# Output products of a tile one step later, with their halves in plain order

## The chip, the cores and the metric

The kernel runs on one core of a Trainium2 chip. Its time is the device time of one execution in microseconds (us), as the median of several. The core has five engines with queues of their own: TensorE (PE) multiplies, VectorE (DVE), ScalarE (ACT) and GpSimd (POOL) work elementwise, and SyncE (SP) issues all DMAs of the main loop from one queue. They meet by semaphores.

## The reference

A cross-attention block: 4 batches of 2048 rows of 640 channels (20 heads of 32) attend to 73 text tokens and 4 image tokens.

```
q = heads(x @ W_q);  k_t, v_t = heads(text @ W_k), heads(text @ W_v)
probs_t = softmax(q k_t / sqrt(32));  text_out = probs_t v_t
qsem = l2norm(probs_t text);  sem = qsem . l2norm(ip)
fused = q k_ip / sqrt(32) + 0.5 sem
probs_ip = softmax(fused) * spatial_mask
out = (text_out + probs_ip v_ip) @ W_out + b_out + x
```

## The kernel before

A prologue (not touched) makes weights and context ready. The main loop takes the rows in 16 tiles of 512 rows, 4 per batch. A tile has 5 slots of 4 heads, a slot two pairs of 128-row blocks. All engines run through the same list of steps p, and a tile has 10 of them. The "offset" of a step is its place p modulo 10, or, for work that trails its tile, counted on from 10 steps before. The order is written out by hand: each engine has a loop over p (from FIRST to LAST) in which it does what is due in that step.

PE does in step p, in this order: the first products (scores) of pair p into ps_S (line 979); the pieces of the output that `out_at(p)` names into two banks, ps_O and ps_O2 (line 1003); the second products of pair p-2 into ps_U (line 1023), which need its transposed probabilities `pts` and DVE's `attn` of the step before; a half of the query products of a later slot (line 1037); where due, the transposes of x (line 1051) or of the image probabilities `pip` (line 1065).

DVE begins a step with the addition of an output half whose last piece ran in step p-1 (line 866: it reads the bank and adds it to `x_in`). Then come the maximum of the scores (line 874), the bias (881), parts of qT and xT (854), and behind the second products the long row of lines 903 to 959. ACT makes the exponentials (line 770) and their 16-bit copies `ph` (782); POOL makes the rest of `ph`, the low part (847). SP then transposes `ph` into `pts` (line 721).

The output of a tile is 8 halves (4 row blocks by 2 column halves), numbered 0 to 7. Half h goes to bank h % 2. Each half has three pieces of 6 matmuls. PE waits ahead of a half's first piece for the addition of the half before it in its bank (`o_added >= n - 1`). `OUT_AT` gives for each offset, from 5 to 14, the (half, piece) pairs; a tile's output runs while the next tile's steps 5 to 9 and the following one's 0 to 4 run.

SP issues in step p, in this order: at some steps the block matrices `kbd` (4 DMAs, line 676) and `xm` (2, line 684) of a new batch; `vw_sb` (692); the transpose `aT` of a slot's attention output (line 701, every odd step), which waits for the output halves of an earlier tile before it overwrites its buffer; the stores of the output (708) by `STORE_AT`; the load of a coming x tile (713) into a ring of 4; the transposes `pts` (721). PE waits for the x load at the first transpose of that tile (1051), for `pts` at line 1023.

Of the kernel before, what the change touches and what calls it, by code (L numbers as in the profile page):

```python
# [5 lines left out]
F32 = mybir.dt.float32  # L6
# [22 lines left out]
def xattn_kernel(nc, x, ctx_in, mask, W_q, W_k, W_v, W_kip, W_vip, W_out, b_out, out):  # L29
# [24 lines left out]
    with top:  # L54
# [32 lines left out]

        prologue(nc, top, locals())
        main_loop(nc, top, locals())


# [444 lines left out]
def main_loop(nc, top, g):  # L536

    P, B, S, C, T, T_ALL, CC = (g[k] for k in "P B S C T T_ALL CC".split())
    XW, COL_G, COL_ONE, COL_V, IPR, HALF, DH, SPLIT = (
        g[k] for k in "XW COL_G COL_ONE COL_V IPR HALF DH SPLIT".split())  # L540
    NI, SLOTS, GK, SCALE = (g[k] for k in "NI SLOTS GK SCALE".split())
# [3 lines left out]
    kt_d, x_d, vw_d, b_d, x, out = (g[k] for k in "kt_d x_d vw_d b_d x out".split())  # L545


    TILES, ALL_SLOTS, PAIRS = NI * B, SLOTS * B, 2 * SLOTS * B
    STEPS = 2 * CC
    OUTS = 2 * SUB  # L550
    X_RING, XT_RING, AT_RING, P_RING, SIP_RING, PH_RING, PT_RING = NI, 9, 10, 3, 3, 2, 2
# [10 lines left out]
    def sb(name, shape, dt):  # L562
        return top.enter_context(nc.sbuf_tensor(name, shape, dt))

    def sem(name):
        return top.enter_context(nc.semaphore(name))
# [3 lines left out]
    vw = sb("vw_sb", [IPR + 1, 2, C], F32R)  # L570
# [13 lines left out]
    at16 = [sb(f"at16_{i}", [P, 2, SUB, P], F16) for i in range(2)]  # L584
    aT = [sb(f"aT{r}", [P, 2 * SUB, P], F16) for r in range(AT_RING)]
# [10 lines left out]
    vw_loaded, cleared = sem("vw_loaded"), sem("cleared")  # L596
# [7 lines left out]
    at_hi, at_lo = sem("at_hi_done"), sem("at_lo_done")  # L604
    aT_loaded = [sem(f"aT_loaded{r}") for r in range(AT_RING)]
# [4 lines left out]
    o_ready, o_added = sem("o_ready"), sem("o_added")  # L610
# [3 lines left out]
    uo = ps_U2[:].rearrange("p (j w) -> p j w", j=2)[:, :, 0:HG * XW].rearrange("p j (h w) -> p j h w", h=HG)  # L614


    FIRST, LAST = -4, STEPS * (TILES + 1) + 7
    XT_AT = {-10: 0, -9: 1, -8: 2, -4: 3, -3: 4}
    OUT_AT = {5: ((0, 0), (0, 1)), 6: ((1, 0), (1, 1)), 7: ((0, 2), (1, 2)), 8: ((2, 0), (2, 1), (2, 2)),
              9: ((3, 0), (3, 1), (3, 2)), 10: ((4, 0), (4, 1)), 11: ((4, 2), (5, 0)), 12: ((5, 1), (5, 2)),  # L620
              13: ((6, 0), (6, 1), (6, 2)), 14: ((7, 0), (7, 1), (7, 2))}
    STORE_AT = {9: 0, 11: 1, 14: 2, 16: 3}
    IP_AT = 5

    def pair_of(p):
        return p if 0 <= p < PAIRS else None

    def slot_of(n):
        return n // 2 if n % 2 == 0 and 0 <= n // 2 < ALL_SLOTS else None
# [15 lines left out]

    def out_at(p):

        i, at = divmod(p - 5, STEPS)
        return [(i - 1, half, piece) for half, piece in OUT_AT[at + 5]] if 0 <= i - 1 < TILES else []

    def ip_at(p):

# [6 lines left out]
    def rows(dram, i):  # L659
        return dram[i // NI].rearrange("(i s p) c -> i p s c", s=SUB, p=P)[i % NI]  # L660

    with nc.Block() as block:
        @block.sync
        def _(sp):
            for p in range(FIRST, LAST):
                for b in range(B):
                    for c in range(CC):
                        if p == max(2 * SLOTS * b + 2 * c - 8, FIRST):

                            if b == 0 and c == 0:  # L670
                                sp.wait_ge(cleared, 3)
                            if b:
                                sp.wait_ge(s_ready, 2 * (SLOTS * b + c) - 8)
                            for h in range(HG):
                                r = slice(h * DH, (h + 1) * DH)
                                sp.dma_start(kbd[r, :, c, h * T_ALL:(h + 1) * T_ALL].bitcast(F32),
                                             kt_d[b, c].rearrange("k p t -> p k t")[r]).then_inc(kbd_loaded[c], 16)
                    for c in range(CC):
                        if p == max(2 * SLOTS * b + 2 * c - 6, FIRST):

                            if b:
                                sp.wait_ge(u_ready, 2 * (SLOTS * b + c) - 8)
                            for tile, n in enumerate(STACK):
                                sp.dma_start(xm[0:n, tile, c * HG:(c + 1) * HG, :],
                                             x_d[b, tile, 0:n, c * HG:(c + 1) * HG, :]).then_inc(xm_loaded[c], 16)
                    if p == 2 * SLOTS * b + 15:

                        if b:
                            sp.wait_ge(o_ready, NI * OUTS * b)
                        else:  # L690
                            sp.dma_start(vw[IPR:IPR + 1].bitcast(F32), b_d).then_inc(vw_loaded, 16)
                        sp.dma_start(vw[0:IPR].bitcast(F32), vw_d[b]).then_inc(vw_loaded, 16)

                m = slot_of(p - 5)
                if m is not None:

                    sp.wait_ge(at_hi, m + 1)
                    sp.wait_ge(at_lo, m + 1)
                    if m >= AT_RING:
                        sp.wait_ge(o_ready, OUTS * ((m - AT_RING) // CC + 1))  # L700
                    sp.dma_start_transpose(aT[m % AT_RING][:], at16[m % 2][:].rearrange("p k s c -> p (k s c)")
                                           ).then_inc(aT_loaded[m % AT_RING], 16)

                for i in range(TILES):
                    if p - STEPS * (i + 1) in STORE_AT:
                        q = STORE_AT[p - STEPS * (i + 1)]
                        sp.wait_ge(o_added, OUTS * i + 2 * q + 2)
                        sp.dma_start(rows(out, i)[:, q], x_in[i % X_RING][:, q, :]).then_inc(x_stored[i % X_RING], 16)
                for j in range(1, TILES):
                    if p == max(STEPS * j - 13, FIRST):  # L710
                        if j >= X_RING:
                            sp.wait_ge(x_stored[j % X_RING], 16 * SUB * (j // X_RING))
                        sp.dma_start(x_in[j % X_RING][:], rows(x, j)).then_inc(x_loaded[j % X_RING], 16)

                if pair_of(p) is not None:

                    sp.wait_ge(ph_ready, p + 1)
                    sp.wait_ge(pl_ready, 2 * (p + 1))
                    if p >= PT_RING:
                        sp.wait_ge(u_ready, p - PT_RING + 1)  # L720
                    sp.dma_start_transpose(pts[p % PT_RING][:].rearrange("p j k c -> p (j k) c"),
                                           ph[p % PH_RING][:].rearrange("p j h k c -> p (j h k c)")
                                           ).then_inc(pts_loaded[p % PT_RING], 16)
            for r in range(X_RING):
                sp.wait_ge(x_stored[r], 16 * SUB * B)

# [124 lines left out]
        def _(v):  # L851
# [8 lines left out]
            for p in range(FIRST, LAST):  # L860

                for i, half, piece in out_at(p - 1):
                    if piece == len(O_PIECES) - 1:
                        v.wait_ge(o_ready, OUTS * i + half + 1)
                        dst = x_in[i % X_RING][:, half // 2, (half % 2) * HALF:(half % 2 + 1) * HALF]
                        nc.vector.scalar_tensor_tensor(out=dst, in0=o_bank[half % 2][:, 0:HALF], scalar=inv_out, in1=dst,  # L866
                                                       op0=ALU.mult, op1=ALU.add).then_inc(o_added, 1)
# [222 lines left out]
```

## Time and profile before

| | |
|---|---|
| median of 3 runs | 1110.35 us (1110.32 to 1112.25) |
| the profiled execution | 1114.77 us |
| its span in the profile | 1112.9 us |
| mean granted clock of TensorE | 0.974 of full |
| PE, DVE, ACT, POOL busy | 92%, 76%, 61%, 52% |
| share of the DMA queue of SP | 76.6% of 16 engines' span |

Times in rows are microseconds from the span's start. The page gives busy time by engine, the waits view gives who waited for whom, the chain gives the work that ended last followed backward (so a piece in it was on the path), the timeline gives instructions in order of time, and the view of one tile (a buffer, here) gives how long its DMAs took from issue to landing. Granted clock 1.00 is 2.4 GHz of TensorE, 0.50 is 1.2 GHz.

### The profile page before, as it was taken

Reading aid. Unit: us, or ns where it says so; the run is one execution under the profiler, and the core shown is the slowest. Engines: PE = TensorE matmul, PEld = TensorE weight load, DVE = VectorE, ACT = ScalarE, POOL = GpSimd, SP = SyncE. Lnnn points to the kernel's source line nnn. Section 1 sums busy time; section 2 is a strip of 40 time slices with the busy share of each in tenths; the row PEclk is TensorE's granted clock in tenths of the full one; section 3 lists DMA queues with packets and bytes.
Section 4 is the critical chain, followed back from the end, with each engine's and each line's share of the span. In section 5 each row is a group of like instructions: output and inputs, shape, how many; then the busy total and the mean of one; then the engine's idle time right before and its main releaser. Section 6 shows DMA issues by size and latency. Waiting matters only on the chain.

```text
span 1112.9 us, 23936 instructions
## 1 busy us (share of the span) xinstructions
PE 1026.0 (92%) x7829; PEld 839.5 (75%) x7829; DVE 840.6 (76%) x2400; ACT 676.1 (61%) x1979; POOL 575.0 (52%) x1535
## 2 busy tenths in 40 slices
PE   6994587899999999999999999999999999999978
PEld 5872466778787878787887878787878787877856
DVE  3145277888888888888888888788878888887862
ACT  1134376766676666766766766676776676676630
POOL 0000255655565665656555656565656656655650
PEclk9798798999999999999999999999999999999989
DMA  9498556877869887968879778878698778877662
GB/s 292 137 210 184 133 112 143 150 161 148 184 130 194 177 166 137 195 136 155 164 159 194 150 161 163 179 138 185 128 199 164 174 146 177 144 143 139 136 115 81
DMA packets 465941, 177.63 MB, mean 160 GB/s; under 512 B 433417, under 2 KB 442917, under 8 KB 465817
## 3 DMA queue, kind: packets, MB, share of 16 engines
q1 hardware_dynamic: 465817, 176.10, 76.6%
q8 instruction: 63, 1.03, 0.4%
q14 instruction: 61, 0.50, 0.1%
HBM read 43.15 MB, written 28.05 MB: 64 GB/s over the span
## 4 chain that ended last, share of the span: by engine, by line
PE 72%; DVE 9%; DMA 4%; issue 2%; POOL 2%; ACT 1%; SPq 1%; DVEq 0%; POOLq 0%
PE ps_O L1003 27%; PE ps_Q L1037 21%; PE ps_U L1023 11%; PE ps_S L979 10%; DMA pts<-ph 3%; PE ps_M L1051 2%; DVE pr L917 1%; DVE n L929 1%; DVE f L933 1%; DVE x_in L866 1%; DVE attn L942 1%; PE ps_M L1065 1%; DVE f L949 1%; DMA x_in<-in_x_dram 1%; ACT pr L770 1%
## 5 line engine op out<-in xcount | busy, mean ns | idle before, releaser
L770 ACT ACTIVATE pr<-ps_S,bias 128x73 f32<-128x73 f32 x1280 | 288.7, 338 | 171.9 <-DVE bias L881 171.9
L847 POOL TENSOR_TENSOR ph<-pr,ph 128x440 f16<-128x440 f32 x320 | 228.2, 734 | 241.2 <-ACT ph L782 241.0
L1003 PE MATMUL ps_O<-wo_hi,aT 128*128 128x320 f16 x1280 | 295.5, 302 | 25.2 <-DVE x_in L866 25.2
L1037 PE MATMUL ps_Q<-xT,wq_hi 128*128 128x512 f32 x800 | 279.7, 415 | 6.2 <-DVE qT L854 6.1
L782 ACT ACTIVATE ph<-pr 128x584 f16<-128x584 f32 x320 | 204.2, 688 | 7.6 <-DMA pts<-ph 2.6
L1003 PE MATMUL ps_O<-wo_lo,aT 128*128 128x320 f16 x640 | 192.2, 300 | 0.0
L1003 PEld LDWEIGHTS ps_O<-wo_hi,aT 128*128 128x128 f16 x1280 | 125.4, 98 | 86.8 <-DVE x_in L866 29.5
L1023 PE MATMUL ps_U<-xm,pts 128*128 128x110 f16 (+1 forms) x2560 | 158.7, 214 | 17.3 <-DMA pts<-ph 16.9
L979 PE MATMUL ps_S<-kbd,qT 128*128 128x308 f32 x960 | 171.0, 314 | 1.1 <-ACT pr L770 1.0
L1037 PEld LDWEIGHTS ps_Q<-xT,wq_hi 128*128 128x128 f32 x800 | 145.9, 190 | 33.5 <-DVE qT L854 8.0
L874 DVE TENSOR_REDUCE smax<-ps_S 128x8 f32<-128x584 f32 x160 | 121.9, 762 | 62.0 <-PE ps_S L979 61.6
L1023 PEld LDWEIGHTS ps_U<-xm,pts 128*128 128x128 f16 (+1 forms) x2560 | 138.3, 99 | 35.0 <-DMA pts<-ph 17.0
L1037 PE MATMUL ps_Q<-xT,wq_lo 128*128 128x512 f32 x400 | 159.1, 398 | 0.0
L979 PEld LDWEIGHTS ps_S<-kbd,qT 128*128 128x128 f32 x960 | 145.4, 191 | 10.9 <-issue 4.8
L929 DVE TENSOR_REDUCE n<-pr 128x8 f32<-128x584 f32 x160 | 121.0, 756 | 0.0
L917 DVE TENSOR_TENSOR pr<-ps_U,pr 128x584 f32<-128x584 f32 x160 | 116.9, 731 | 0.0
L903 DVE COPY nd<-ps_U 128x40 f32<-128x40 f32 x160 | 31.3, 196 | 98.1 <-PE ps_U L1023 98.0
L804 POOL TENSOR_TENSOR yt<-y 128x16 f32<-128x16 f32 x240 | 51.5, 215 | 80.5 <-DVE y L959 67.7
L821 POOL TENSOR_TENSOR at<-attn,at 128x512 f16<-128x512 f32 x80 | 92.6, 1158 | 0.0
L1003 PE MATMUL ps_O<-vw_sb,pipT 81*128 81x320 f32 x384 | 91.7, 347 | 0.0
L1037 PEld LDWEIGHTS ps_Q<-xT,wq_lo 128*128 128x128 f32 x400 | 76.0, 190 | 14.5
L754 ACT ACTIVATE f<-f 128x64 f32<-128x64 f32 x80 | 20.5, 256 | 107.3 <-DVE f L949 107.3
(163 smaller groups left out, 1380.1 us busy)
## 6 DMA issues: line engine op xcount, KB each, us to landing
x_in<-in_x_dram SPq DMA_DIRECT2D x16, 1280.0 KB, 6.7
out_dram<-x_in SPq DMA_DIRECT2D x64, 320.0 KB, 3.1
w_k<-in_L_xattn_W_k_dram SPq DMA_DIRECT2D x5, 512.0 KB, 9.1
w_ip<-in_L_xattn_W_k_ip_dram SPq DMA_DIRECT2D x1, 2560.0 KB, 11.9
w_v<-in_L_xattn_W_v_dram SPq DMA_DIRECT2D x1, 2560.0 KB, 19.8
w_ip<-in_L_xattn_W_v_ip_dram SPq DMA_DIRECT2D x1, 2560.0 KB, 10.3
pts<-ph SPq DMA_TRANSPOSE x160, 4.4
xm<-x_d SPq DMA_DIRECT2D x20, 110.0 KB
```

What stands on the lines that cost most here:

```text
L770: last = nc.scalar.activation(pr[p % P_RING][:, j, h, :], sc[:, j, h, 0:T], ACT.Exp, bias=bias[p % 2][:, j, h:h + 1], scale=SCALE)
L782: last = nc.scalar.activation(hi[:, :, col:col + T], pr[p % P_RING][:].rearrange("p j h t -> p (j h) t"), ACT.Copy)
L804: nc.gpsimd.tensor_tensor(yt[:], y[:], y[:], ALU.mult).then_inc(newton_step, 1)
L821: nc.gpsimd.tensor_tensor(at16[m % 2][:, 1], attn[m % 2][:].rearrange("p s h d -> p s (h d)"), at16[m % 2][:, 0], ALU.subtract).then_inc(a ...
L847: nc.gpsimd.tensor_tensor(lo, full[:, :, t0:t1], one[:, :, 0, t0:t1], ALU.subtract).then_inc(pl_ready, 1)
L874: nc.vector.tensor_reduce(smax[p % 2][:], sc[:, :, :, 0:T], AX.X, ALU.max).then_inc(max_done, 1)
L917: nc.vector.tensor_tensor(pr[u % P_RING][:], uo[:, :, :, 0:T], pr[u % P_RING][:], ALU.mult).then_inc(prod_done, 1)
L929: nc.vector.tensor_reduce(n2[un % 2][:, subs], pr[u % P_RING][:], AX.X, ALU.add).then_inc(n2_done, 1)
L979: last = nc.tensor.matmul(g["ps_S"][j][:, 0:GK], qT[slot % 2][a][:, q * P:(q + 1) * P], kbd[:, m, slot % CC, :], start=(a, m) == PASSES[0] ...
L1003: last = nc.tensor.matmul(o_bank[half % 2][:, 0:HALF], stationary, moving, start=(k, a, b_) == O_MMS[0], stop=(k, a, b_) == O_MMS[-1])
L1023: last = nc.tensor.matmul(uo[:, j, h, :], pts[u % PT_RING][0:n, j, 2 * h + tile, :], xm[0:n, tile, k0 * HG + h, :], start=tile == 0, stop= ...
L1037: last = nc.tensor.matmul(ps_Q[:], wq[a][:, c, k * P:(k + 1) * P], xT[(CC * i + c) % XT_RING][b_][:], start=(c, a, b_) == Q_MMS[0], stop=( ...
```

## The change

The output of a tile begins at offset 6 instead of 5 and ends at 15 instead of 14. Its halves run in plain order: half 0 wholly, half 1, and so on; before, halves 0 and 1 were interleaved. In the order before, half 0 ends at 7 and half 2, of the same bank, begins at 8; in the new order each bank is left for two steps between its last use and its next. Step 8 has two pieces instead of three, step 5 three instead of two. The stores run at offsets 10, 13, 15 and 17 instead of 9, 11, 14 and 16, the load of the next x tile one step later (`STEPS * j - 12`; at step -2 instead of -3 for the first). On SP the transposes aT and the load of `vw_sb` move from ahead of the stores, the x load and `pts` to behind them. The loop has one step more.

```diff
-    FIRST, LAST = -4, STEPS * (TILES + 1) + 7
+    FIRST, LAST = -4, STEPS * (TILES + 1) + 8
     XT_AT = {-10: 0, -9: 1, -8: 2, -4: 3, -3: 4}
-    OUT_AT = {5: ((0, 0), (0, 1)), 6: ((1, 0), (1, 1)), 7: ((0, 2), (1, 2)), 8: ((2, 0), (2, 1), (2, 2)),
-              9: ((3, 0), (3, 1), (3, 2)), 10: ((4, 0), (4, 1)), 11: ((4, 2), (5, 0)), 12: ((5, 1), (5, 2)),
-              13: ((6, 0), (6, 1), (6, 2)), 14: ((7, 0), (7, 1), (7, 2))}
-    STORE_AT = {9: 0, 11: 1, 14: 2, 16: 3}
+    OUT_AT = {6: ((0, 0), (0, 1)), 7: ((0, 2), (1, 0)), 8: ((1, 1), (1, 2)), 9: ((2, 0), (2, 1), (2, 2)),
+              10: ((3, 0), (3, 1)), 11: ((3, 2), (4, 0)), 12: ((4, 1), (4, 2)), 13: ((5, 0), (5, 1), (5, 2)),
+              14: ((6, 0), (6, 1), (6, 2)), 15: ((7, 0), (7, 1), (7, 2))}
+    OUT_FROM = min(OUT_AT)
+    STORE_AT = {10: 0, 13: 1, 15: 2, 17: 3}
...
-        i, at = divmod(p - 5, STEPS)
-        return [(i - 1, half, piece) for half, piece in OUT_AT[at + 5]] if 0 <= i - 1 < TILES else []
+        i, at = divmod(p - OUT_FROM, STEPS)
+        return [(i - 1, half, piece) for half, piece in OUT_AT[at + OUT_FROM]] if 0 <= i - 1 < TILES else []
...
-                    if p == max(STEPS * j - 13, FIRST):
+                    if p == max(STEPS * j - 12, FIRST):
                         if j >= X_RING:
                             sp.wait_ge(x_stored[j % X_RING], 16 * SUB * (j // X_RING))
                         sp.dma_start(x_in[j % X_RING][:], rows(x, j)).then_inc(x_loaded[j % X_RING], 16)
...
# the blocks of aT and vw_sb, which stood between the loads of xm and the stores, now stand here:
+                m = slot_of(p - 5)
+                if m is not None:
+
+                    sp.wait_ge(at_hi, m + 1)
+                    sp.wait_ge(at_lo, m + 1)
+                    if m >= AT_RING:
+                        sp.wait_ge(o_ready, OUTS * ((m - AT_RING) // CC + 1))
+                    sp.dma_start_transpose(aT[m % AT_RING][:], at16[m % 2][:].rearrange("p k s c -> p (k s c)")
+                                           ).then_inc(aT_loaded[m % AT_RING], 16)
+                for b in range(B):
+                    if p == 2 * SLOTS * b + 15:
+
+                        if b:
+                            sp.wait_ge(o_ready, NI * OUTS * b)
+                        else:
+                            sp.dma_start(vw[IPR:IPR + 1].bitcast(F32), b_d).then_inc(vw_loaded, 16)
+                        sp.dma_start(vw[0:IPR].bitcast(F32), vw_d[b]).then_inc(vw_loaded, 16)
```

## Rows read from the trace of the kernel before

**Rows 1.** The page, part 1: busy us, share of the span, instructions.
```profile
PE 1026.0 (92%) x7829; PEld 839.5 (75%) x7829; DVE 840.6 (76%) x2400; ACT 676.1 (61%) x1979; POOL 575.0 (52%) x1535
```

**Rows 2.** Waits of PE, 211 to 1050: who waited for whom, us, times, longest.
```profile
PE ps_O L1003 <- DVE x_in L866: 20.9, 14, 1.6
...
PE ps_U L1023 <- DMA pts<-ph: 0.4, 1, 0.4
```

**Rows 3.** The chain, 454 to 510: start us, us, what ran.
```profile
460.05 0.84 PE ps_S L979 x6
...
467.95 2.66 PE ps_O L1003 x18
...
473.36 0.84 PE ps_S L979 x6
...
481.71 0.81 PE ps_U L1023 x16
...
484.88 1.05 PE ps_S L979 x6
```

**Rows 4.** Timelines of DVE and ACT in step 58: start, us, engine, line.
```profile
467.35 1.00 DVE L866 SCALAR_TENSOR_TENSOR x_in<-ps_O,inv,x_in 128x320 f32<-128x320 f32 x2
...
469.29 1.80 ACT L770 ACTIVATE pr<-ps_S,bias 128x73 f32<-128x73 f32 x8 [1.53 <-DVE bias L881]
```

**Rows 5.** Timeline of SP, 461 to 490; pts(56), x load, pts(57) and pts(58).
```profile
461.96 1.83 SPq L721 DMA_TRANSPOSE pts<-ph  x1
...
465.74 0.57 SPq L713 DMA_DIRECT2D x_in<-in_x_dram  x1
466.64 9.22 SPq L721 DMA_TRANSPOSE pts<-ph  x2
```

**Rows 6.** The page, part 6: DMA issues, KB each, median us to landing.
```profile
x_in<-in_x_dram SPq DMA_DIRECT2D x16, 1280.0 KB, 6.7
...
pts<-ph SPq DMA_TRANSPOSE x160, 4.4
```

**Rows 7.** Tile pts, 466 to 468: the one transpose issued at 466.64.
```profile
DMA to landing us min/median/max: 9.0/9.0/9.0
```

**Rows 8.** Timeline of SP, 523 to 533: the load and pts(67).
```profile
525.01 0.57 SPq L713 DMA_DIRECT2D x_in<-in_x_dram  x1
525.90 5.70 SPq L721 DMA_TRANSPOSE pts<-ph  x1
```

**Rows 9.** Tile pts, 525.5 to 527: the one transpose issued at 525.90.
```profile
DMA to landing us min/median/max: 7.8/7.8/7.8
```

**Rows 10.** Timeline of SP, 574 to 596: steps 77 and 78, a new batch.
```profile
585.04 1.29 SPq L713 DMA_DIRECT2D x_in<-in_x_dram  x1
586.43 5.82 SPq L721 DMA_TRANSPOSE pts<-ph  x1
592.30 2.06 SPq L676 DMA_DIRECT2D kbd<-kt_d  x4
```

**Rows 11.** Tile pts, 586 to 588: the one transpose issued at 586.43.
```profile
DMA to landing us min/median/max: 8.7/8.7/8.7
```

**Rows 12.** The head: timeline of SP, 118 to 140, and waits of PE to 211.
```profile
126.36 2.39 SPq L676 DMA_DIRECT2D kbd<-kt_d  x4
128.80 0.88 SPq L684 DMA_DIRECT2D xm<-x_d  x2
...
PE ps_M L1051 <- DMA x_in<-in_x_dram: 3.5, 1, 3.5
```

**Rows 13.** Behind the last stall: busy us by engine with PE clock, chain, PE waits.
```profile
1060.90:1064.30 3.40, 3.40 (x21) 2.51 (x20) 0.25 (x3) 3.08 (x10) 1.42 (x7) 0.50 0.62 117
...
1059.73 3.91 PE ps_O L1003 x18
...
PE ps_O L1003 <- DVE x_in L866: 4.4, 3, 2.4
```

**Rows 14.** The chain at the end, 1050 to 1113: 132 output matmuls in a row.
```profile
1091.29 18.35 PE ps_O L1003 x132
```

More of the change, by code:

```diff
@@ L685, in _ @@
                                              x_d[b, tile, 0:n, c * HG:(c + 1) * HG, :]).then_inc(xm_loaded[c], 16)
[L686 to L702, printed above, removed]
                 for i in range(TILES):
```

## The prediction

> **What bounds the kernel now.** I read the page first: TensorE (PE) is busy for 92% of the span and no other engine comes near [rows 1]. Then the waits of PE between 211 and 1050 us, the steady part: it waits 20.9 us for the addition of the output (line 866), 14 times and never over 1.6, and 0.4 us for the transposes of the probabilities (pts) [rows 2]. So a steady step lasts as long as PE's own work in it, save one step per tile. The chain through a tile shows that step. I write U(p) for the second products (line 1023) of step p; they need the transposes pts(p-2). In step 58 the output of half 2 may start only once VectorE (DVE) has added half 0, whose last piece ran in step 57. DVE is still at its work behind U(57) and issues the addition at 467.35; PE resumes at 467.95 [rows 3]. PE had been through its first products long before, and the gap is 1.5 us.
>
> Last, the DMA queue of SyncE (SP). The load of the next x tile (1.3 MB) goes out at 465.74, one transpose of outputs (aT) behind pts(56), and pts(57) follows at 466.64 [rows 5]. A pts transpose lands after 4.4 us in the median [rows 6], but this one takes 9.0 [rows 7]: it lands 9.9 us after the load went out. The same holds in every tile with a load: 13 of them from 227 us on, landing 8.6 to 10.1 us after their load, with a median of 9.7. The lowest kind is 525.01 to 525.90 + 7.8 [rows 8, 9], the highest 585.04 to 586.43 + 8.7 [rows 10, 11]. PE does not wait for it today only because U(59) comes after the long step 58: the stall that the change removes is also what covers the load.
>
> **The output steps.** Before, half 0 ends at offset 7 and half 2 begins at 8 in its bank; all other pairs have two steps between them. After it, every pair has two. The addition of a half runs at the head of DVE's next step, and PE asks for it in the step after that, so no wait on line 866 is left in steady state. Step 8 also gives six matmuls to step 5. A matmul of the output costs 18.35/132 = 0.139 us [rows 14], so six are 0.83. Step 58 lasts 7.8 us now; without the gap and the six it would be about 5.3. What is late next is the exponential: today two additions stand ahead of the maximum (467.35 for 1.00 us), and the exponentials run from 469.29 for 1.80, to 471.09 [rows 4]. One addition fewer brings that forward by nearly half of the 1.00, to 470.63, and PE's first products of step 59 can start at 470.8 or so, where they started at 473.36 [rows 3]. Counting the overlap of that row with its neighbours, I take 2.45 us off step 8. Fourteen tiles have the stall in steady state (steps 18 to 148): -34.3. Step 5 grows by 0.83 in 13 tiles (25 to 145): +10.8. The addition that comes to step 6 delays its maximum by 0.5; step 6 has that much room before PE's next first products. Net so far -23.5 us.
>
> **The load, moved by a step.** It now goes out in step 8, with pts(8) behind it. pts(8) is needed by U(10), not U(9), but step 8 is no longer long. Worked on tile 50 to 59: pts(57) is issued at 466.64 as before (it waits for GpSimd, not for the load). The load follows pts and aT as it does today, 465.74 - 461.96 = 3.78 us after the transpose issue [rows 5]: 470.42. U(60) started at 481.71 [rows 3] and can start at 481.71 - 2.45 = 479.26. pts(58), whose issue comes some 3 us after the load (today 0.7 to 2.0), alone would land in time. Behind the load it lands at 470.42 + 9.9 = 480.32. I take 9.9, since the rows with the longest distance between load and transposes (1.4 to 2.0 us) gave 9.7, 9.9 and 10.1; the bounds are 8.6 and 10.1. PE waits 1.1 us. A later U(60) also hides the 0.2 us that the first products wait in step 61 (1.05 for 0.85) [rows 3], so 0.9 is left. Ten tiles: +9.0 (0 to +11).
>
> **Where a batch changes** (loads at steps 38, 78, 118) the four kbd and two xm loads stand in the same step, and they stand ahead of the x load. Today they come a step later: 2.06 us of issues for kbd and 0.88 for xm [rows 10, 12]. With the gaps between them the load goes out 3.0 us later, the wait at U(40), U(80), U(120) is 1.1 + 3.0 = 4.1, less the 0.2, less the 0.4 in all of today [rows 2]: 3 x 3.9 - 0.4 = +11.3 (+7 to +14).
>
> **The clock.** In the last tile PE waited 2.35 us, and then the granted clock was 0.50 (1.2 GHz) for 3.4 us; 18 output matmuls took 3.91 us where they took 2.66 in tile 50 [rows 13, 3], so 1.25 was lost in these and up to 1.7 (half of 3.4) in the whole stretch. The 14 waits of at most 1.6 us left the clock at full. A wait of 4.1 is beyond the one that cost, so I charge 1.6 to each of the three: +4.8 (0 to +10, the latter with two such stretches each). [...]
>
> **The head.** The first x load (j = 1) moves from step -3 to -2, past four kbd and two xm issues: 126.36 for 2.39 and 128.80 for 0.88, some 2.8 us of queue with its own row. PE waits 3.5 us for just this load [rows 12], so nothing hides it: +2.8 (+2 to +3.4). The long wait on pts(7) behind the second load becomes one on pts(8), at a step where more of PE's work follows at half clock: +0.9 (0 to 1.8). Step 15 loses its 12 matmuls (1.7 us), of which DVE and the transposes take back about half: -0.8.
>
> **The other queues.** On SP aT and vw_sb are moved past the stores, the x load and pts. aT waits for output halves of an earlier tile, now finished in PE's step 5 ahead of U; its place behind pts(5) keeps that wait off pts. Six steps pass before a fresh aT of slot 0 is read, and two for the last slot: nothing. Stores come a step later, the store of rows q still one step after the addition: nothing. The ring for x: the load still follows the last store by a step: nothing. Each of these is covered by at least one whole step of PE's work (5.3 us); without that cover a late store or aT would show as a wait of SP, with pts queued behind it.
>
> **The end.** The stall of step 158 and its half-clock stretch go (2.35 + 1.6), six matmuls leave it, but 18 matmuls (2.5 us) move from the steady part into the drain, step 155 grows by 0.83, and half 7 of tile 14 (18 matmuls) now stands ahead of the last transposes of pip. The drain hangs on DVE and GpSimd (4.4 us of waits for line 866 in three places) [rows 13]. Together I take +0.2, between -3 and +3.
>
> **Sum.** -34.3 + 10.8 + 9.0 + 11.3 + 4.8 + 2.9 + 0.2 = +4.7 us. The profiled execution took 1114.77 us (its span is 1112.9), 4.4 over the median of the three runs, 1110.35. On its own scale that makes 1119.5; on the median's, 1115.0. All times below are on the median's.
>
> **A rule of the skill, weighed.** The row shows the transposes landing 1.9 to 3.4 us after the load ahead of them, whose own landing takes 6.7 [rows 6]. The Trainium skill (DMA: Bandwidth & Descriptors, Queues, rings and completion order) says that an SDMA engine takes the descriptors of one ring in order, while completions need not be in order. By order alone the transposes can never pass the load, and the sum stands; if completion out of order let them pass, the case "not displaced" below would hold. The trace speaks for order: not one of 13 passed.
>
> **The rivals.** (a) The forecast, 0.45: 1115.0, by itself 1111.5 to 1118.5. (b) The clock stays at full, or only half of these costs come: -4.8, so 1110.3, give or take 3; 0.2. (c) The transposes come on the early side, as in the tile of 525 us (8.7 after the load): then U(10) waits for nothing in ten tiles (-9.0), 2.8 in the three others (-3.9), and the clock stays: 1097.4; 0.2. For it speaks that the low kind is seen in four of 13; against it that these had the transposes close behind the load. (d) The load doesn't displace pts(8) at all, since it has 3 us of lead: -20.4, so 1090; 0.05. Against it speaks that the load alone takes 6.7. (e) Slower still: each lands 10.1 or more after its load, as at 585 us, or the short waits bring the clock down as well: 2.6 and more on top, 1117.6 to 1122; 0.1. That the wait on line 866 only moves to another pair is excluded by the order of the pieces. The break-even stands at a cost of 20.4 us for the 13 loads, 1.6 per load; I have 25.1 (1.9), so it is close.
>
> **How the numbers follow.** About 0.2% (2.2 us) is what a measurement can tell. Slower: 0.38 of (a), 0.03 of (b), 0.1 of (e): 0.51. Same: 0.07 of (a), 0.12 of (b): 0.19. Faster: 0.05 of (b), 0.2 of (c), 0.05 of (d): 0.30. The range leaves out (d), the better half of (c) and the tail of (e): 1101 to 1119.
>
> **What would show it.** Right: waits on line 866 in steady state near 0, a wait of some 1 us for pts at U(20), U(30), U(50), ..., of 4 us at U(40), U(80), U(120) with a granted clock of 0.5 behind them, and a first wait for the x load of 6 us. Wrong: U(10) without a wait for pts, or pts(8) landing within 5 us of its issue. A steady tile now lasts 59.3 us; I expect 58.6 in the plain ones (59.3 - 2.45 + 0.83 + 0.9) and about 63 at the three others.

## The result, and the profile after

The changed kernel takes 1122.32 us (median of 4 runs, 1120.38 to 1125.02) where the kernel before takes 1111.07; the ratio is 1.0102, 95% interval 1.0077 to 1.0127. It is slower, by 11 us where I had 5, and 3 us beyond the end of my range. The profiled execution took 1121.45 us, with a span of 1119.7. Times and ratios go by fast runs; a run over 1.5% above the fastest of its kernel is left out.

The page of the changed kernel, part 1 (as [rows 1]). In its views the lines of PE, DVE, ACT and POOL have moved down by one (866 is 867, 1003 is 1004, 1023 is 1024). On SyncE (SP) the line of pts is now 704, that of aT 715, of vw_sb 724 and of the x load 696. In the kernels of the experiments they can stand up to twenty lines lower.

```profile
PE 1027.2 (92%) x7829; PEld 839.8 (75%) x7829; DVE 832.5 (74%) x2400; ACT 677.4 (61%) x1979; POOL 576.5 (51%) x1535
```

PE does the same work in the same busy time (1026.0 before), so the time went into waiting and into what follows it. The waits of PE between 211 and 1050 us (us in total, times, longest), which answer to [rows 2]:

```profile
PE ps_U L1024 <- DMA pts<-ph: 12.8, 8, 4.0
PE ps_O L1004 <- DMA vw_sb<-vw_d: 10.3, 4, 4.5
PE ps_U L1024 <- issue: 1.0, 2, 0.8
```

The 20.9 us for the output's addition are gone, all fourteen. In their place stand 12.8 us for pts, which the prediction has, and 10.3 us for vw_sb (the small weights of a batch), which it has not. The row "issue" names no cause, but its waits are for pts too: U(90) starts 0.1 us after pts(88) has landed. Of the three pieces of an output half only the third reads vw_sb. For a new batch the first such piece, that of half 0, stands in step 17, 57, 97 or 137, and all four waits fall there. It is the same step in the kernel before: the output begins a step later now, but the first reader of vw_sb has not moved.

Here is the second of them. First SyncE's queue in the kernel before, then in the changed one (start us, us, what was issued), each around the vw_sb load of step 55:

```profile
450.80 1.75 SPq L721 DMA_TRANSPOSE pts<-ph  x1
452.60 1.17 SPq L692 DMA_DIRECT2D vw_sb<-vw_d  x1
453.87 1.23 SPq L701 DMA_TRANSPOSE aT<-at  x1
```

```profile
460.93 1.98 SPq L704 DMA_TRANSPOSE pts<-ph  x1
463.02 1.62 SPq L715 DMA_TRANSPOSE aT<-at  x1
464.69 0.57 SPq L724 DMA_DIRECT2D vw_sb<-vw_d  x1
```

Step 55 begins on PE (its first products) at 448.8 before and at 454.2 after. The load leaves 3.8 us into the step before, and 10.5 us into it after: it now stands behind pts(55), which waits until ScalarE and GpSimd have written this step's probabilities, and behind aT. (The pts of the first view is pts(54), that of the second pts(55).) PE, in the changed kernel:

```profile
469.61 0.30 PE L1004 MATMUL ps_O<-wo_hi,aT 128*128 128x320 f16 x1 [2.46 <-DMA vw_sb<-vw_d]
```

It resumes 4.9 us after the load's issue. Before, the load left at 452.60, and by the same 4.9 us was there at 457.5; PE's first output matmul of step 57 came at 460.7. There were 3.2 us of room, and the move takes 6.7. Step 55 has become 0.9 longer, which leaves 2.6, and the wait is 2.5.

The parts that I had forecast are there too. Step 58 in the changed kernel, the timeline of PE (the first products of steps 58, 59 and 60), answers to [rows 3]:

```profile
474.14 1.09 PE L980 MATMUL ps_S<-kbd,qT 128*128 128x308 f32 x6
...
479.52 1.01 PE L980 MATMUL ps_S<-kbd,qT 128*128 128x308 f32 x6
...
485.38 1.01 PE L980 MATMUL ps_S<-kbd,qT 128*128 128x308 f32 x6
```

Step 58 lasts 5.4 us. At the change of a batch, SyncE's queue around step 78 (answers to [rows 10]):

```profile
593.93 1.24 SPq L715 DMA_TRANSPOSE aT<-at  x1
595.23 2.24 SPq L677 DMA_DIRECT2D kbd<-kt_d  x4
597.51 0.88 SPq L685 DMA_DIRECT2D xm<-x_d  x2
598.43 0.41 SPq L696 DMA_DIRECT2D x_in<-in_x_dram  x1
598.95 8.22 SPq L704 DMA_TRANSPOSE pts<-ph  x2
```

The x load stands behind kbd and xm, and pts(78) behind it lands 8.2 us after its own issue:

```profile
DMA to landing us min/median/max: 8.2/8.2/8.2
```

U(80) waits 4.0 us, U(40) 3.4 and U(120) 3.1. After each the clock halves. For the one of tile 40, PE's row and two windows (us, busy us of PE, PEld, DVE, ACT, POOL, granted clock, DMA share, GB/s):

```profile
368.68 1.40 PE L1024 MATMUL ps_U<-xm,pts 128*128 128x110 f16 x16 [3.36 <-DMA pts<-ph]
```

```profile
364.00:369.00 5.00, 1.64 (x16) 1.04 (x15) 2.43 (x10) 2.87 (x11) 2.95 (x13) 1.00 1.17 231
369.00:373.00 4.00, 4.00 (x23) 3.35 (x20) 2.11 (x6) 0.99 (x2) 2.36 (x5) 0.57 1.15 148
```

A plain tile (no new batch) is another matter. SyncE's queue around step 68, and the landing of the one transpose issued at 539.75 (answers to [rows 8, 9]):

```profile
535.02 1.61 SPq L715 DMA_TRANSPOSE aT<-at  x1
536.69 0.57 SPq L696 DMA_DIRECT2D x_in<-in_x_dram  x1
539.75 5.89 SPq L704 DMA_TRANSPOSE pts<-ph  x2
```

```profile
DMA to landing us min/median/max: 4.9/4.9/4.9
```

So pts(68) lands 3.06 + 4.9 = 8.0 us after the load went out, not 9.9, and U(70) comes at 8.8: no wait. A plain tile without a wait for vw_sb lasts 57.6 to 58.7 us (59.3 before), where I had 58.6.

### The profile page after: what moved, and what is told of

It reads as the page before. It is cut to its first block, busy times and chain, and to the rows that moved or that the text cites. A ratio compares the mean times of both kernels' runs of the same rounds, so it can differ in the third digit from the quotient of the medians.

```text
span 1119.7 us, 23936 instructions
## 1 busy us (share of the span) xinstructions
PE 1027.2 (92%) x7829; PEld 839.8 (75%) x7829; DVE 832.5 (74%) x2400; ACT 677.4 (61%) x1979; POOL 576.5 (51%) x1535
## 4 chain that ended last, share of the span: by engine, by line
PE 67%; DMA 8%; DVE 6%; issue 2%; ACT 2%; SPq 2%; POOL 2%; DVEq 0%; ACTq 0%; POOLq 0%
PE ps_O L1004 24%; PE ps_Q L1038 21%; PE ps_S L980 10%; PE ps_U L1024 10%; DMA pts<-ph 6%; PE ps_M L1052 2%; DMA vw_sb<-vw_d 2%; ACT pr L771 1%; POOL ph L848 1%; DVE pr L918 1%; DVE n L930 1%; ACT ph L783 1%; SPq L677 1%; SPq L715 1%; DMA x_in<-in_x_dram 1%
## 5 line engine op out<-in xcount | busy, mean ns | idle before, releaser
L1004 PE MATMUL ps_O<-wo_hi,aT 128*128 128x320 f16 x1280 | 294.5, 301 | 13.9 <-DMA vw_sb<-vw_d 10.3
L875 DVE TENSOR_REDUCE smax<-ps_S 128x8 f32<-128x584 f32 x160 | 121.6, 760 | 63.4 <-PE ps_S L980 63.2
## 6 DMA issues: line engine op xcount, KB each, us to landing
w_ip<-in_L_xattn_W_v_ip_dram SPq DMA_DIRECT2D x1, 2560.0 KB, 10.4
```

The costliest lines, as they stand in the source:

```text
L875: nc.vector.tensor_reduce(smax[p % 2][:], sc[:, :, :, 0:T], AX.X, ALU.max).then_inc(max_done, 1)
L1004: last = nc.tensor.matmul(o_bank[half % 2][:, 0:HALF], stationary, moving, start=(k, a, b_) == O_MMS[0], stop=(k, a, b_) == O_MMS[-1])
```

## The experiments

Each was run beside the kernel before on the same chip; the ratio is to it. "Waits" are PE's in the steady part, 211 to 1045 or 1050 us, from the profiled execution, without the rows "issue". The profiled execution is one of several. Those of a2_first_load and a7_vw_before_at were the slowest of their kernels (8.5 and 4.0 us over the median), those of a5_load_first and c3_load_behind the fastest (9.7 and 6.1 us under it): their traces show which wait is there, not what the median is made of.

| kernel | median us | ratio (95%) | waits for vw_sb / pts / line 866 |
|---|---|---|---|
| before (this chip; 1112.4 to 1113.6 on the others) | 1111.07 | 1 | 0 / 0.4 / 20.9 |
| after | 1122.32 | 1.0102 (1.0077 to 1.0127) | 10.3 / 12.8 / 0 |
| a1_vw_front (after, vw_sb back in front) | 1111.06 | 0.9983 (0.9960 to 1.0005) | 0 / 11.8 / 0 |
| a7_vw_before_at (after, vw_sb ahead of aT, both behind pts) | 1117.84 | 1.0051 (1.0033 to 1.0069) | 6.0 / 14.5 / 0 |
| a6_queue_back (after, vw_sb and aT back in front) | 1101.49 | 0.9891 (0.9858 to 0.9924) | 0 / 9.4 / 0 |
| b4_vw_only (before, vw_sb behind pts) | 1121.47 | 1.0070 (1.0054 to 1.0086) | 7.8 / 0.6 / 18.6 |
| b5_at_only (before, aT behind pts) | 1116.01 | 1.0028 (1.0005 to 1.0051) | 0 / 2.3 / 20.6 |
| b1_queue_only (before, both behind pts) | 1134.32 | 1.0185 (1.0149 to 1.0222) | 14.5 / 3.2 / 16.7 |
| a2_first_load (after, first x load a step earlier) | 1121.93 | 1.0078 (1.0055 to 1.0101) | 10.6 / 13.4 / 0 |
| a3_batch_behind (after, kbd and xm behind pts and aT) | 1120.48 | 1.0059 (1.0041 to 1.0076) | 10.4 / 10.1 / 0 |
| a5_load_first (after, x load ahead of kbd and xm) | 1112.09 | 0.9984 (0.9964 to 1.0004) | 10.3 / 4.7 / 0 |
| c2_vw_and_load (after, vw_sb in front, x load first) | 1094.30 | 0.9832 (0.9814 to 0.9849) | 0 / 5.5 / 0 |
| c3_load_behind (after, vw_sb in front, x load behind pts) | 1116.03 | 1.0015 (0.9994 to 1.0037) | 0 / 1.5 / 0 |
| c4_all_front (after, vw_sb and aT in front, x load first) | 1089.32 | 0.9792 (0.9750 to 0.9834) | 0 / 3.0 / 0 |

**Is it vw_sb?** The changed kernel with this one load put back ahead of the stores, the x load and pts:

```diff
+                for b in range(B):
+                    if p == 2 * SLOTS * b + 15:
+                        ...
+                        sp.dma_start(vw[0:IPR].bitcast(F32), vw_d[b]).then_inc(vw_loaded, 16)
                 for i in range(TILES):
                     if p - STEPS * (i + 1) in STORE_AT:
...
-                for b in range(B):
-                    if p == 2 * SLOTS * b + 15:
-                        ...
-                        sp.dma_start(vw[0:IPR].bitcast(F32), vw_d[b]).then_inc(vw_loaded, 16)
```

> The changed kernel, with the load of vw_sb put back ahead of the stores, the x load and pts in its step (15, 55, 95, 135); aT stays behind pts. Theory A (the late vw_sb is the cost I left out): PE's wait for vw_sb, 10.3 us in 4 places, is gone, and with it the half-clock stretch of some 2 us behind the first of them, so 10 to 12.5 us less than the changed kernel: about 1110 to 1112. Rival B (the wait only hides another one behind it, pts(15) or aT of the last slot): the wait goes over to a DMA beside it, and less than 4 us are won: 1118 or more.

Measured: 1111.06 us, ratio 0.9983; 1.2% less than the changed kernel, or 11 to 13 us. The waits of PE, 211 to 1045:

```profile
PE ps_U L1024 <- DMA pts<-ph: 11.8, 8, 3.6
PE ps_U L1024 <- issue: 1.0, 2, 0.6
```

The row for vw_sb is gone and nothing takes its place; the waits for pts stay. By tiles, tile 10 is 5.7 us shorter than in the changed kernel, tiles 50, 90 and 130 by 2.5, 1.9 and 1.8; the others differ by 1.0 less to 1.6 more. The waits at the plain loads come up a little, from 1.0 to 2.1 us at U(20), U(60), U(90), U(100) and U(130): behind a wait for vw_sb, PE comes later to the next U, which had covered some of them. The place of vw_sb is the missing term. Without it the change would have made no difference that can be measured.

**What holds vw_sb up?** The same two blocks in the changed kernel, both still behind pts, with vw_sb ahead of aT:

```diff
+                for b in range(B):
+                    if p == 2 * SLOTS * b + 15:
+                        ...
                 m = slot_of(p - 5)
                 if m is not None:
...
-                for b in range(B):
-                    if p == 2 * SLOTS * b + 15:
-                        ...
```

> The changed kernel with the vw_sb loads put ahead of aT instead of behind it; both stay behind pts. Theory A (what stands between pts and vw_sb on SP's queue is the aT transpose, 1.3 to 1.8 us of wait and issue in the four steps 15, 55, 95, 135, so vw_sb leaves that much earlier): the first product waits for vw_sb 4 to 6 us in all instead of 10.3, and with less half clock after them the median is 6 to 10 us less, 1112 to 1117 us, ratio 1.001 to 1.006. Rival B (vw_sb is late because of pts alone, and aT's place costs through the x load instead, as the 10 us between aT behind and aT in front suggest): vw_sb's waits stay at 8 us or more and the median is 1118 to 1122 us, ratio 1.006 to 1.010.

Measured: 1117.84 us, 4.5 less than the changed kernel, and waits for vw_sb of 6.0:

```profile
PE ps_O L1005 <- DMA vw_sb<-vw_d: 6.0, 4, 2.8
```

The waits are at the end of A's range and so is the ratio (1.0051 in 1.001 to 1.006); the median lies just above its 1112 to 1117. So 1.1 us per load is aT's share, and the other 6.0 us stay with vw_sb right behind pts. The rest of the gain can't be read from this trace, whose execution took as long as the profiled one of the changed kernel (1121.85 and 1121.45): it waits 4.3 us less for vw_sb and 1.7 more for pts. Between 200 and 1050 us both have 17.1 us at half clock.

**The queue order alone, in the kernel before.** Three kernels: before with vw_sb behind pts, with aT behind pts, and with both, everything else untouched. The edit of the last:

```diff
-                    if p == 2 * SLOTS * b + 15:
-                        ...
-                m = slot_of(p - 5)
-                if m is not None:
-                    ...
...
                     sp.dma_start_transpose(pts[p % PT_RING][:].rearrange("p j k c -> p (j k) c"),
                                            ...
+                m = slot_of(p - 5)
+                if m is not None:
+                    ...
+                for b in range(B):
+                    if p == 2 * SLOTS * b + 15:
+                        ...
```

> The kernel before, with the load of vw_sb alone moved behind pts in its step; aT stays ahead of the stores. b1_queue_only, with aT moved as well, came out 1.0185 of the kernel before, more than the 14.5 us of waits for vw_sb in its trace. Theory A (vw_sb is most of it, aT's place costs the rest through pts and later loads): 10 to 15 us over the kernel before, 1.009 to 1.0135, with waits for vw_sb of 8 to 12 us. Rival B (all of it is vw_sb, its waits and the half clock behind them): 18 us or more. Rival C (all of it is aT ahead of which vw_sb must queue): under 4 us, since vw_sb goes out a transpose earlier than in b1.

> The kernel before with aT alone moved behind the x load and the pts transpose; vw_sb keeps its place. Theory A (aT's place costs little by itself, and the +20.6 us of both loads moved are what it does to vw_sb and to the step of the x load together): 1111 to 1115 us, ratio 0.998 to 1.002. Rival B (it costs the rest of the +20.6 by itself: 20.6 - 7.8 = 12.8 us): 1121 to 1127 us, ratio 1.007 to 1.013, and the waits of the first line-866 output product stay near their 20.9 us while others come up on top.

> The kernel before, with the order of the queue changed and nothing else: aT and vw_sb behind pts. Steps of the output, stores and x load as before. Theory A: a wait of PE for vw_sb of 2 to 4.5 us in each of 4 places appears at its line of output products, 8 to 13 us slower than the kernel before: 1119 to 1123. Rival B (the lateness comes from the output's move by a step, not from the queue): within 2 us of the kernel before.

Measured: +7.8, +3.1 and +20.6 us (by the ratios). Waits of PE from 211 on with vw_sb alone moved, and then with both:

```profile
PE ps_O L1004 <- DVE x_in L867: 18.6, 14, 1.6
PE ps_O L1004 <- DMA vw_sb<-vw_d: 7.8, 4, 2.2
```

```profile
PE ps_O L1004 <- DVE x_in L867: 16.7, 13, 1.6
PE ps_O L1004 <- DMA vw_sb<-vw_d: 14.5, 4, 4.3
```

The two moves are not additive: 7.8 + 3.1 = 10.9, and together they cost 20.6. aT hardly costs by itself: by the code its first reader comes 4 to 10 steps after its issue. But it pushes vw_sb back, which has no room left: the same load of step 55 with both moved, 11.6 us into PE's step:

```profile
452.78 8.13 SPq L704 DMA_TRANSPOSE pts<-ph  x2
461.01 1.25 SPq L714 DMA_TRANSPOSE aT<-at  x1
462.31 0.57 SPq L724 DMA_DIRECT2D vw_sb<-vw_d  x1
```

and alone, 9.7 us into it:

```profile
457.86 2.94 SPq L714 DMA_TRANSPOSE pts<-ph  x1
460.85 0.57 SPq L724 DMA_DIRECT2D vw_sb<-vw_d  x1
```

The waits for it then reach 2.9 to 4.3 us each, and all four are followed by 3.4 us at half clock (from 225.5, 467.8, 710.2 and 952.5 us) that the kernel with vw_sb alone does not have. That accounts for the 12.8 us between the two: 6.7 of waits for vw_sb, 4 x 1.6 of clock, 2.6 more of waits for pts, 1.9 less for line 866, 13.8 in all; from step 15 to step 158 the two traces differ by 14.4. vw_sb alone cost a little less than theory A had, aT alone fell between the theories, close to A, and both together cost more than either of b1_queue_only's theories allowed; the missing idea was that the one move takes the other's room.

**And aT in the changed kernel?** Both loads back in front, the rest as changed, so this is the shift of the output, its stores and the x load by a step without the new order of aT and vw_sb. The edit against a1_vw_front:

```diff
                for b in range(B):
                    if p == 2 * SLOTS * b + 15:
                        ...
+                m = slot_of(p - 5)
+                if m is not None:
+                    ...
                for i in range(TILES):
                    if p - STEPS * (i + 1) in STORE_AT:
...
-                m = slot_of(p - 5)
-                if m is not None:
-                    ...
```

> The changed kernel with both loads that it had put behind the pts transpose (aT and vw_sb) back ahead of the stores, the x load and pts, as the kernel before has them; the output's steps, the stores' steps and the x load's step stay as changed. Theory A (only vw_sb's place costs; aT's place costs nothing once vw_sb is early): 1110 to 1113 us, as with vw_sb alone in front (1111.06), ratio 0.996 to 1.001, pts landings as there. Rival B (aT behind pts costs by itself, as the +20.6 us of the queue order alone in the kernel before against +7.8 of vw_sb alone suggest): some 5 to 12 us less than 1111, 1099 to 1106 us, ratio 0.988 to 0.994. Rival C (aT ahead of the x load holds up pts in the step where both go out, and the x load with it): 1113 to 1120 us, more waits of the first product on pts.

Measured: 1101.49 us, ratio 0.9891, as rival B says: aT's place costs another 0.9% here, where in the kernel before it costs 0.3%. (It had been moved to keep its wait for the output halves off pts; no run shows a gain from that.) The x load now stands in step 8, one behind an aT of step 7, and with aT behind pts(7) it is right ahead of the load: the load leaves 10.6 us after the first products of step 7, and 8.6 to 10.5 us with aT in front (plain tiles). Waits of PE:

```profile
PE ps_U L1025 <- DMA pts<-ph: 9.4, 5, 3.1
```

The small waits of the plain tiles (0.4 to 0.6 at U(20), U(60), U(90), U(130)) are gone. Of the three large ones those at U(40) and U(120) are shorter, 3.6 to 2.9 and 3.6 to 2.4; that at U(80) is as before, 3.0 and 3.1. Behind the one at U(120) the clock is at half for a shorter time as well. Windows of step 120, first with aT behind pts (a1_vw_front), then in front:

```profile
825.25:837.21 11.96, 8.35 (x47) 6.66 (x46) 5.28 (x18) 4.32 (x13) 6.68 (x19) 0.72 0.96 212
```

```profile
822.96:832.68 9.72, 7.29 (x48) 5.73 (x46) 5.28 (x18) 4.33 (x13) 6.67 (x19) 0.83 0.99 220
```

The same step is 2.2 us shorter: 1.2 us less of waiting (3.6 and 2.4), and 3.4 us of half clock instead of 6.8. Waits (4.3 us) and clock (1.7) make 6.0 of the 7.3 us by which the two traces part between steps 20 and 158; the rest I have not traced. So the shift on its own gains 11 us; the new order of the queue costs 21 to 23, of which vw_sb is 11 to 13.

**The head.** The changed kernel with the first x load (j = 1) at step -3 as before:

```diff
-                    if p == max(STEPS * j - 12, FIRST):
+                    if p == (STEPS * j - 12 if j > 1 else -3):
```

> The changed kernel, with the first x load (j = 1) at step -3 again, the others as changed. Theory A (nothing behind it hides those 2.8 us): PE waits 3.5 us for it instead of 6.4, 2.5 to 3 us less than the changed kernel: 1119 to 1120. Rival B (the waits for pts in the head absorb it): within 1 us of the changed kernel.

Measured: 1121.93 us, ratio 1.0078: 2.7 us under the changed kernel by the ratios, 0.4 by the medians, and the intervals overlap, so the time doesn't show a gain. The wait is shorter all the same. Waits of PE up to 211 us, the changed kernel, then this one:

```profile
PE ps_M L1052 <- DMA x_in<-in_x_dram: 6.4, 1, 6.4
```

```profile
PE ps_M L1052 <- DMA x_in<-in_x_dram: 3.4, 1, 3.4
```

But little of it is left. PE begins step 8 2.3 us earlier than in the changed kernel, and step 15 only 0.7 earlier, since it waits longer for pts in between. So rival B is right in part.

**The change of a batch, tried twice.** The changed kernel with kbd and xm of batches 1 to 3 behind pts and aT, and, in another kernel, with the x load first of all in its step, ahead of them:

```diff
-                for b in range(B):
+                for b in range(1):
                    for c in range(CC):
                        if p == max(2 * SLOTS * b + 2 * c - 8, FIRST):
...
+                for b in range(1, B):
+                    for c in range(CC):
+                        if p == max(2 * SLOTS * b + 2 * c - 8, FIRST):
+                            ...
```

> The changed kernel, with the kbd and xm loads of batches 1 to 3 moved to the end of their step on the queue, behind pts and aT; those of batch 0 as changed. Theory A (these six issues ahead of the x load make the long waits at U(40), U(80), U(120)): each of these falls from 3.1-4.0 us to 1 or less and leaves the clock at full, 10 to 14 us less than the changed kernel: 1108 to 1112. Rival B (the x load alone makes them, or they reappear a step later, at pts(39) behind kbd and xm): 5 us or less are won.

```diff
+                for j in range(1, TILES):
+                    if p == max(STEPS * j - 12, FIRST):
+                        ...
                 for b in range(B):
                     for c in range(CC):
                         if p == max(2 * SLOTS * b + 2 * c - 8, FIRST):
```

> The changed kernel, with the x load put first in its step on the queue, ahead of kbd and xm; vw_sb as changed. It undoes the first load's delay (its step -2 begins with it) and the order in steps 38, 78, 118. Theory A: PE's wait for the first load falls from 6.4 to some 3.5, those at U(40), U(80), U(120) from 3.1-4.0 to 1 or less, and their half-clock stretches go: 13 to 18 us less than the changed kernel, 0.994 to 0.998 of the kernel before. Rival B (a3_batch_behind won only 4.8 us of the changed kernel's 11: kbd and xm hold up pts(38) wherever they stand in the step, because the queue is full of issues there): 3 to 7 us less, 1.004 to 1.008.

Measured: 1120.48 us (ratio 1.0059, 0.43% under the changed kernel) and 1112.09 us (0.9984, 1.2% under it by the ratios, 0.9% by the medians, with runs from 1102 to 1113). The first repairs little, as its rival B says: kbd and xm of step 76 now stand behind pts(76) and in the way of pts(77), so the x load still leaves 13.5 to 14.0 us into step 77, and U(40), U(80) and U(120) wait 2.9, 1.9 and 2.5 us. With the load first they wait 1.1, 0.8 and 0.8 us, no half clock follows, and the first x load's wait is down to 3.4 as well. Waits of PE from 211 to 1050, with the load first:

```profile
PE ps_O L1004 <- DMA vw_sb<-vw_d: 10.3, 4, 4.6
PE ps_U L1024 <- DMA pts<-ph: 4.7, 6, 1.1
```

The waits for vw_sb are all there. Given back are 7.8 us of waits at the three batch changes, 3.0 of a wait in the head and up to 4.8 of clock, 15.6 in all, for 10 to 13 us measured. The time lies between the theories, near A. That the x load behind kbd and xm makes the long waits is shown; that each term has the size I gave it is not, since this trace is the kernel's fastest execution.

**Both repairs**, vw_sb in front and the x load first, and then aT in front as well:

> Both repairs on the changed kernel: vw_sb ahead of stores and pts, the x load first in its step. What is left of the change is the output's new order and steps. Theory A (the bank wait is gone for good, the cost lay in the queue alone): tiles of 57.6 to 58.3 us everywhere against 59.3, so 18 to 25 us less than the kernel before, ratio 0.978 to 0.984. Rival B (the new order is itself dearer than its gain: fuller steps 5, waits for the exponentials, a longer drain): a ratio of 0.99 or more.

> The changed kernel with vw_sb and aT ahead of the stores, and the x load ahead of the kbd and xm loads in its step. Theory A (of the two loads only vw_sb's place counts): 1093 to 1096 us, as with vw_sb in front and the x load first (1094.3), ratio 0.981 to 0.985. Rival B (aT's place counts by itself): 1083 to 1090 us. Rival C (aT ahead of pts makes pts late in some steps): 1096 to 1103 us, with more waits on pts than the 5.5 us there.

Measured: 1094.30 us (0.9832), as theory A has it, and 1089.32 us (0.9792, 0.9750 to 0.9834), in rival B's range. Waits of PE from 211 to 1045, first of the one with aT behind pts, then of the one with aT in front:

```profile
PE ps_U L1024 <- DMA pts<-ph: 5.5, 9, 1.0
PE ps_U L1024 <- issue: 2.5, 4, 1.0
PE ps_S L980 <- ACT pr L771: 2.2, 2, 1.5
```

```profile
PE ps_U L1025 <- DMA pts<-ph: 3.0, 7, 1.0
PE ps_S L981 <- ACT pr L772: 2.5, 2, 2.0
```

No wait there is over 1.0 us on a DMA, and between 190 and 1030 us the granted clock never falls. Both beat the kernel before and the changed one. By their intervals the gain of the second over the first is not settled, as these overlap; that aT in front also gained from a1_vw_front to a6_queue_back (intervals apart) speaks for it.

**Is it the load that displaces pts, or does pts come late of itself?** As the first of these, with vw_sb in front, but the x load behind pts in its step (the edit of the load alone, against the changed kernel):

```diff
-                for j in range(1, TILES):
-                    if p == max(STEPS * j - 12, FIRST):
-                        ...
...
                     sp.dma_start_transpose(pts[p % PT_RING][:].rearrange("p j k c -> p (j k) c"),
                                            ...
+                for j in range(1, TILES):
+                    if p == max(STEPS * j - 12, FIRST):
+                        ...
```

> The changed kernel with vw_sb ahead again, and the x load behind pts in its step (8) instead of ahead of it. Theory A (pts lands late only behind the load, and pts(9), now the one behind it, is needed as late as pts(8)): pts(8) lands 4.4 to 5 us after its issue, pts(9) 5.5 to 7, U(10) waits for nothing in plain tiles; but kbd and xm still stand ahead of pts at a new batch, with waits of 1 to 2.5 at U(40) or U(41). Within 4 us of c2_vw_and_load. Rival B (x comes too late for its first transposes at the end of step 10): PE waits for the x load in every tile, 1 us or more each, 15 us or more above c2.

Measured: 1116.03 us, 1.0015; 22 us over c2_vw_and_load, which differs only in the load's place, as rival B has it. Waits of PE:

```profile
PE ps_M L1053 <- DMA x_in<-in_x_dram: 11.3, 11, 1.7
PE ps_U L1025 <- issue: 5.4, 3, 2.5
PE ps_U L1025 <- DMA pts<-ph: 1.5, 4, 0.6
```

From U(20) on, the plain tiles' waits for pts behind the load are gone (0.2 us at U(30) is left), so it was the load that held it up; but now x itself is late, in 11 tiles. At a new batch the wait for pts is not gone but two steps later: the three waits under "issue" are at U(42), U(82) and U(122), each of which starts 0.1 us after pts(40), pts(80) or pts(120) has landed. The load has little room in either direction. The traces of the two kernels differ by 16 us, not 22, of which waits are 8 in the steady part and tile 0 is 3; where the rest lies I have not traced.

## Why the prediction was right and wrong

- **The sign** was right by luck. With vw_sb alone put back (a1_vw_front), all terms of my sum are still in the kernel, and it takes 0.9983 of the kernel before (0.9960 to 1.0005): between 4.4 us less and 0.6 more, where my sum said 4.7 more. The 11 to 13 us that make the change slower come from a term that I did not have.
- **The step that failed: "The other queues".** It reads that aT and vw_sb are moved past the stores, the x load and pts, and then works out the room of aT, the stores and the ring alone, and says that each "is covered by at least one whole step". vw_sb gets no sentence of its own, so it stood at nothing without a reason. Its room was 3.2 us, and it was moved by 6.7. Only 3.6 of these are issues (1.98 of pts(55), 1.62 of aT); the rest is the wait of pts(55) for its probabilities. The runs: waits for vw_sb of 10.3 us, 11 to 13 us won with it repaired alone (a1_vw_front), and 7.8 us lost with it alone moved in the kernel before (b4_vw_only). No rival had it, since the rivals were made from the terms of the sum.
- **aT** stood at nothing too, with a room of six and two steps. By the code the room is larger: aT is read 11 steps after its issue for slot 0 and 4 for the last. PE never waits for aT, but its place still costs 0.3% in the kernel before and 0.9% in the changed one, where the x load leaves later behind it and the waits for pts are longer (a6_queue_back).
- **The term that was mis-sized: the plain loads, +9.0.** Of the ten places that it names, U(90) waited 0.8 us and U(130) 0.2, the others not at all: 1.0, and 2.1 in a1_vw_front. I took the landing of pts at 9.9 us after the load went out, from the rows in which the transposes followed it by 1.4 to 2.0 us. What holds better is the distance to the load's own landing. In six of the ten plain tiles pts follows the load by 2.6 to 3.1 us and lands 1.7 to 1.9 after the load has landed: 8.0 to 8.3 after it went out where the load took 6.1 to 6.4, and 9.1 to 9.7 where it took 7.4 to 8.1. U came 8.3 to 9.8 after the load. In the other four, behind a wait for vw_sb, pts followed by 4.6 to 5.5 us, landed 9.0 to 9.8 after the load, and U came at 10.4 to 11.8. The lower rows of before had shown the short landing ([rows 8, 9], 8.7); rival (c) had this for the plain tiles.
- **The head.** The first wait for x was 6.4 us for 6.3. But the long wait for pts did not grow by 0.9, it fell, from 5.3 us at U(9) to 3.5 at U(10), and PE begins step 17 only 0.7 us later than before, where I had 2.9.
- **How the errors add up.** The two profiled executions differ by 6.7 us (1121.45 and 1114.77). In them the forecast's 4.7, with 12.5 for vw_sb (the four waits of 10.3 and the half clock that is left behind the first), less 8.0 for the plain loads, 2.2 for the head and 0.8 for the end (-0.6 where I had +0.2) makes 6.2. So errors of 12.5 and of 11.0 stood against each other. The medians differ by 11.3: the profiled execution of the kernel before was 3.7 us over its median and that of the changed kernel 0.9 under, and these 4.6 us no trace shows.
- **What held.** The waits on line 866: 0. Step 8: 5.4 to 5.5 us in most tiles for about 5.3. Step 5: 6.2, or 0.9 more. Batch changes: 3.4, 4.0 and 3.1 us for 4.1, each with 3.4 us at 1.2 GHz behind it. Batch tiles 62.4 to 63.4 us for 63.
- **The rule of the skill.** In the changed kernel, in all 14 tiles from step 8 on, pts landed behind the load ahead of it, by 1.7 to 3.3 us, and with the load behind pts the plain tiles from U(20) on waited for pts only 0.2 us, at U(30) (c3_load_behind). The Trainium skill (DMA: Bandwidth & Descriptors, Queues, rings and completion order) has the descriptors of a ring taken in order; the traces agree, as far as landings can show it.

## What to carry to other kernels

When a change moves several operations on one queue, list each with three numbers: how far it moves (waits of the operations it is moved behind included), how long it takes to land, and when its first reader comes. Here a small load that goes out four times cost as much (11 to 13 us) as the place of the 1.3 MB loads behind kbd and xm (10 to 13). Before a stall is removed, look at which transfers had their cover in it. In this kernel the largest transfer of the step belonged first on the queue, as its landing sets that of the transposes behind it; put behind them, it was late itself. And compare a sum with the executions that the rows come from: a trace can lie several us off the median.

## What the runs showed of the hardware that I had not expected

- What a stall costs in clock is not a fixed price, and its length alone doesn't tell it. With stalls of 2.4 to 3.1 us (a6_queue_back) the granted clock was 0.5 (1.2 GHz) for 3.4 us behind each. With the stalls of 3.0 to 3.6 us at U(40), U(80) and U(120) in a1_vw_front and a7_vw_before_at it was 3.4 or 6.8, the latter beginning up to 1.3 us ahead of the stall's end, or, at the 3.5 us at U(80) of a7_vw_before_at, none. Stalls of 2.5, 1.8 and 1.6 in the changed kernel left it at full.
- Two moves on one queue cost about twice their sum: 7.8 and 3.1 us alone, 20.6 together, with aT ahead of vw_sb.
- A transpose queued behind a 1.3 MB load keeps SyncE itself busy with its issue: 5.7 us for the one behind the load [rows 8], and 1.8 to 2.0 for one with nothing ahead of it (460.93 for 1.98). In all 14 tiles of the kernel before from step 8 on, that issue ended 0.1 to 0.3 us before the load ahead of it landed. So a transpose behind a load delays not only itself but every issue after it, until about the load's landing.
